# A transformer block with attention and a selective scan: scan states as one stream over four batches, the next batch's scan inputs made during this batch's attention

**Profiler page.** One profiled execution on the slowest core, in us unless ns is written; L12 is line 12 of the kernel. 1 busy time (PEld: TensorE's weight loads), 2 busy tenths in 40 slices (PEclk: granted clock), 3 DMA queues, 4 the chain that ended last, 5 costly groups with the idle time before them and its releaser, 6 DMA issues. The chain is left out here.

```text
span 1408.4 us, 16235 instructions
## 1 busy us (share of the span) xinstructions
PE 1105.4 (78%) x5665; PEld 753.1 (53%) x5665; DVE 1010.7 (72%) x1056; ACT 581.3 (41%) x1195; POOL 604.8 (43%) x130
## 2 busy tenths in 40 slices
PE   5997778698877777897778688977763498999997
PEld 2455564444555444355564344556532387777776
DVE  2448997974689897637997974489979786656545
ACT  2276662215666522166663313766624432111110
POOL 0116976700568774008786820368778200000000
PEclk9997988798889997987888888978875599999999
DMA  6422201014132100422211005122430200202010
GB/s 206 127 47 61 69 31 38 8 58 123 24 91 53 46 15 1 137 69 51 58 45 42 10 4 147 23 61 76 183 146 0 89 10 0 91 0 89 8 53 30
DMA packets 38490, 85.28 MB, mean 61 GB/s; under 512 B 6852, under 2 KB 7124, under 8 KB 36360
## 3 DMA queue, kind: packets, MB, share of 16 engines
q1 hardware_dynamic: 38408, 84.22, 19.7%
HBM read 50.52 MB, written 8.59 MB: 42 GB/s over the span
## 5 line engine op out<-in xcount | busy, mean ns | idle before, releaser
L1144 POOL TENSOR_TENSOR S<-du,Bbc 128x2048 f32<-128x2048 f32 x64 | 442.1, 6911 | 151.6 <-PE ps L669 142.5
L669 PE MATMUL ps<-ident,S 128*128 128x128 f32 x1024 | 182.5, 329 | 171.9 <-DVE yT L890 155.7
L876 DVE TENSOR_TENSOR_SCAN S<-dA,S 128x2048 f32<-128x2048 f32 x64 | 302.2, 4722 | 17.2 <-POOL S L1144 17.2
L669 PEld LDWEIGHTS ps<-ident,S 128*128 128x128 f32 x1024 | 138.7, 168 | 228.6 <-DVE yT L890 104.2
L870 DVE TENSOR_REDUCE nmax<-ps 128x2 f32<-128x256 f32 (+3 forms) x128 | 103.9, 817 | 143.9 <-PE ps L629 138.4
L1067 ACT ACTIVATE dA<-dt,A_c 128x511 f32<-128x511 f32 x256 | 168.3, 716 | 87.8 <-DVE S L876 87.7
L1036 ACT ACTIVATE probs<-ps,nmax 128x128 f32<-128x128 f32 (+3 forms) x256 | 132.4, 525 | 148.4 <-DVE nmax L870 147.6
L890 DVE SCALAR_TENSOR_TENSOR yT<-ps,CT,yT 128x512 f32<-128x512 f32 x240 | 169.0, 739 | 14.8 <-PE ps L669 13.0
L1317 PE MATMUL ps<-xhi,whi 128*128 128x512 f32 x352 | 143.5, 408 | 15.9 <-DVE fa L1413 12.6
L638 PE MATMUL ps<-ident,probs 128*128 128x128 f32 x640 | 117.8, 327 | 39.3 <-ACT probs L1036 38.9
L1317 PE MATMUL ps<-xlo,whi 128*128 128x512 f32 x352 | 142.5, 405 | 0.0
(11 more groups left out here) (120 smaller groups left out, 1809.1 us busy)
## 6 DMA issues: line engine op xcount, KB each, us to landing
heads<-parts SPq DMA_DIRECT2D x192, 128.0 KB
Bbc<-b_rows SPq DMA_DIRECT2D x64, 256.0 KB, 3.2
weights<-in_ffn_w SPq DMA_DIRECT2D x11, 768.0 KB, 11.9
rows<-in_x SPq DMA_DIRECT2D x4, 1024.0 KB, 7.4
residual<-in_x SPq DMA_DIRECT2D x4, 1024.0 KB, 5.6
x_dram<-residual SPq DMA_DIRECT2D x4, 1024.0 KB, 4.2
rows<-x_dram SPq DMA_DIRECT2D x4, 1024.0 KB, 5.2
residual<-x_dram SPq DMA_DIRECT2D x4, 1024.0 KB, 7.3
```

Source lines behind the costliest of these rows:

```text
L669: mm = pe.transpose(cut(ps[:, 6 + t % 2, :], c), cut(S[:, n % SRING, c, :], t), ident[:])
L876: dve.tensor_tensor_scan(flat(S[:, n % SRING, :, :]), flat(dA[:, n % 2, :, :]), flat(S[:, n % SRING, :, :]), 0.0, ALU.mult, ALU.add).then_ ...
L1144: pool.tensor_tensor(S[:, n % SRING, :, :], du[:], Bbc[:, n % BRING, :].unsqueeze(1).broadcast_to([P, KC, SEQ]), ALU.mult).then_inc(dBu_do ...
```

**Starting point.**

- median of 3 runs: 1412.26 us
- profiled execution, span: 1408.4 us
- TensorE busy: 1105.4 us (78%)
- VectorE busy: 1010.7 us (72%)
- ScalarE busy: 581.3 us (41%)
- GpSimd busy: 604.8 us (43%)
- scans (VectorE, L876): 64, 302.2 us busy, median of one 4.42 us
- state products (GpSimd, L1144): 64, 442.1 us busy, mean of one 6.91 us

**Computes.**

```python
# x: (4, 512, 512), ctx: (4, 512, 256), everything float32
h = layernorm(x)
q, k, v = heads(h @ Wq.T + bq), heads(h @ Wk.T + bk), heads(h @ Wv.T + bv)      # 16 heads of 32
s = q @ k.T / sqrt(32); s = where(causal, -inf, s) + alibi
x = x + merge(softmax(s) @ v) @ Wo.T + bo

z = layernorm(x)
c = silu(causal_conv(ctx @ in_proj.T, taps=4) + conv_b)                          # 512 channels
dt_low, B, C = split(c @ x_proj.T, [16, 16, 16])
dt = softplus(dt_low @ dt_proj.T + dt_b)
for l in range(512):                                                             # 16 states a channel
    state = state * exp(dt[l] * A) + (dt[l] * c[l]) * B[l]
    y[l] = state @ C[l]
x = x + (y + D * c) * silu(z)

g = layernorm(x)
x = x + (silu(g @ Wg.T) * (g @ Wu.T)) @ Wd.T                                     # hidden 1408, int weights
```

**Change tried.** All loops over batches are unrolled into one plan of the whole mixer part, and scan states are numbered through, 0 to 63, with their buffers and semaphores. The convolution, dt and softplus of the next batch, and its first norm, stand in pairs 9 to 31 of this batch's attention; u, dt, du and C get a second buffer. The first two states (of 16; one in batch 0) of a batch stand in the turnover before its attention, the last three (4.5 in batch 3) in the turnover behind it, and the others are spread over all 32 pairs. Batch 0 makes its scan inputs wholly before its attention. The rows of the norms and the copy of v move from VectorE to ScalarE; the bias of v is folded into the output bias. The products with v use one PSUM bank instead of two, and the projections inside attention one bank instead of two. Wv and Wo share one tile, which is loaded anew for each use. In the last batch 7 of 11 feed-forward weight blocks are shifted during attention.

```diff
-def scan_steps(first, count):
-    return [("state", divmod(k, 2)) for k in range(first, min(first + count, 2 * STATE))]
-def attention_plan(more):
-    prepare = [["xdbl_out"], ["dt0", "CT"], ["dt_out0", "CT_out", "dt1"], ["dt_out1", "dt2"], ["dt_out2", "dt3"], ["dt_out3", "q2"],
-               ["exp", "q_out2", "k2"], ["ln", "soft0", "k_out2", "q3"], ["soft1", "q_out3", "k3"], ["k_out3"], ["soft2"],
-               ["soft3", "ahead0"], ["ahead1"], ["ahead2"], ["ahead3", "scan"]]
-    steps, k = [], 0
+STATES = BATCH * STATE
+LAST = BATCH - 1
+BEFORE = {0: 2, 1: 4, 2: 4, 3: 4}
+AFTER = {0: 6, 1: 6, 2: 6, 3: 9}
+LATE = {0: [("q", 1)], 1: [("q_out", 1), ("k", 1)], 2: [("k_out", 1), ("q", 2)],
+        3: [("split_hi", 1), ("split_lo", 1), ("q_out", 2), ("k", 2)],
+        4: [("stack0", 1), ("k_out", 2), ("q", 3)], 5: [("q_out", 3), ("k", 3)], 6: [("k_out", 3)], 7: [("stack1", 1)],
+        10: [("split_hi", 2), ("split_lo", 2)], 12: [("stack0", 2)], 15: [("stack1", 2)],
+        18: [("split_hi", 3), ("split_lo", 3)], 20: [("stack0", 3)], 23: [("stack1", 3)]}
+AHEAD = {9: [("xin", 0)], 10: [("xin_out", 0), ("xin", 1)], 11: [("xin_out", 1), ("xin", 2)], 12: [("xin_out", 2), ("xin", 3)],
+         13: [("xin_out", 3), ("conv", 0)], 14: [("conv", 1)], 15: [("conv", 2)], 16: [("conv", 3)], 17: [("u", 0)], 18: [("xdbl", 0)],
+         19: [("xdbl_out", 0), ("dt", 0)], 20: [("dt_out", 0), ("CT", 0)], 21: [("CT_out", 0), ("dt", 1)],
+         22: [("dt_out", 1), ("dt", 2)], 23: [("dt_out", 2), ("dt", 3)], 24: [("dt_out", 3)], 25: [("exp", 0)],
+         26: [("ln", 0), ("soft", 0)], 27: [("soft", 1)], 28: [("load_x", 0), ("soft", 2)], 29: [("soft", 3)], 31: [("stats1", 0), ("rows1", 0)]}
+WEIGHTS_AT = {19: (0,), 20: (1,), 21: (2,), 24: (8,), 25: (3,), 26: (9,), 27: (4,)}
+def half_states(b, first, last):
+    return [("state", b, divmod(k, 2)) for k in range(first, last)]
+def start_plan():
+    steps = [(w, 0, n) for w, n in (
+        ("xin", 0), ("xin_out", 0), ("xin", 1), ("xin_out", 1), ("xin", 2), ("xin_out", 2), ("xin", 3), ("xin_out", 3),
+        ("conv", 0), ("conv", 1), ("conv", 2), ("conv", 3), ("u", 0), ("xdbl", 0), ("stats1", 0), ("rows1", 0), ("xdbl_out", 0),
+        ("dt", 0), ("CT", 0), ("dt_out", 0), ("CT_out", 0), ("dt", 1), ("dt_out", 1), ("dt", 2), ("dt_out", 2), ("dt", 3), ("dt_out", 3),
+        ("exp", 0), ("ln", 0), ("soft", 0), ("xnT", 0), ("soft", 1), ("q", 0), ("k", 0), ("soft", 2), ("soft", 3),
+        ("ahead", 0), ("scan", 0), ("q_out", 0), ("k_out", 0), ("split_hi", 0), ("split_lo", 0), ("stack0", 0), ("stack1", 0), ("ahead", 1),
+        ("v", 0), ("v_out", 0))]
+    states = half_states(0, 0, BEFORE[0])
+    for t in range(1, TT):
+        steps += [("v", 0, t), ("v_out", 0, t)] + states[t - 1:t]
+    return steps + states[TT - 1:]
+def attention_plan(b):
+    states = half_states(b, BEFORE[b], 2 * STATE - AFTER[b])
+    steps, k = [("pair", b, -1), ("load_wo", b, 0)], 0
+    if b < LAST:
+        steps.append(("load_ctx", b + 1, 0))
     for p in range(PAIRS):
-        steps.append(("pair", p))
-        g, i = p // (2 * TT) + 1, p % (2 * TT)
-        if g < GROUPS:
-            steps += {1: [("split_hi", g)], 2: [("split_lo", g)], TT - 1: [("stack", (g, 0))], 2 * TT - 1: [("stack", (g, 1))]}.get(i, [])
-        if p < len(prepare):
-            for name in prepare[p]:
-                steps.append((name.rstrip("0123"), int(name[-1]) if name[-1].isdigit() else 0))
+        steps.append(("pair", b, p))
+        steps += [(w, b, n) for w, n in LATE.get(p, [])]
+        if p == 7 and b == 0:
+            steps.append(("bo", b, 0))
+        if p == 9:
+            steps.append(("add_bo", b, 0))
+        if b < LAST:
+            steps += [(w, b + 1, n) for w, n in AHEAD.get(p, [])]
         else:
-            now = EARLY * (p + 1 - len(prepare)) // (PAIRS - len(prepare)) - k
-            steps += scan_steps(k, now)
-            k += now
-        if p == STATS_AT and more:
-            steps.append(("stats1", 0))
-        if p == ROWS_AT and more:
-            steps.append(("rows1", 0))
+            steps += [("weights", b, m) for m in WEIGHTS_AT.get(p, ())]
+        now = len(states) * (p + 1) // PAIRS
+        steps += states[k:now]
+        k = now
     return steps
-def turnover_plan(old, new):
-    rest = scan_steps(EARLY, 2 * STATE)
-    steps = []
-    if old:
-        steps += [("den", 0), rest[0], ("rec", 0), rest[1]]
-        del rest[:2]
-        for t in range(TT):
-            steps += [("wo", t)] + rest[:1] + ([("weights", t - 1)] if t > 0 and not new else [])
-            del rest[:1]
-        steps += [("stats2", 0)] + rest[:1] + [("rows2", 0)]
-        del rest[:1]
-    elif new:
-        steps += [("stats1", 0), ("rows1", 0)]
-    if not new:
-        cuts = [TT - 1 + (MC - TT + 1) * i // len(rest) for i in range(len(rest) + 1)]
-        rest = [s for i, r in enumerate(rest) for s in [r] + {1: [("z", 0)], 2: [("stats3", 0)], 4: [("rows3", 0)]}.get(i, []) + [("weights", m) for m in range(cuts[i], cuts[i + 1])]]
-    if new:
-        steps.append(("xnT", 0))
-        for m in range(KC):
-            if m not in LATE:
-                steps.append(("q", m))
-            if old:
-                steps += rest[:2]
-                del rest[:2]
-    if old:
-        steps += rest + ([("z", 0)] if new else [])
-    if new and old:
-        steps += [("xin", 0), ("y", 0), ("k", 0), ("gate", 0), ("k", 1), ("conv", 0), ("g", 0)]
-    elif new:
-        steps += [("xin", 0), ("k", 0), ("k", 1), ("conv", 0)]
-    else:
-        steps += [("y", 0), ("gate", 0), ("g", 0)]
-    if new:
-        steps += [("split_hi", 0), ("split_lo", 0), ("stack", (0, 0)), ("stack", (0, 1)),
-                  ("conv", 1), ("v", 0), ("conv", 2), ("v", 1), ("conv", 3), ("v", 2), ("u", 0), ("v", 3), ("xdbl", 0)]
+def turnover_plan(b):
+    s = half_states(b, 2 * STATE - AFTER[b], 2 * STATE)
+    steps = [("pair", b, PAIRS), ("den", b, 0), s[0], ("rec", b, 0), s[1], ("wo", b, 0)]
+    if b == LAST:
+        early = [m for ms in WEIGHTS_AT.values() for m in ms]
+        w = [("weights", b, m) for m in range(MC) if m not in early]
+        return steps + [w[0], ("wo", b, 1), s[2], w[1], ("wo", b, 2), s[3], w[2], ("wo", b, 3), s[4], w[3], ("stats2", b, 0), s[5], ("rows2", b, 0),
+                        ("z", b, 0), ("load_rows", b, 0), s[6], s[7], ("zs", b, 0), ("stats3", b, 0), ("rows3", b, 0), s[8], ("y", b, 0), ("gate", b, 0), ("g", b, 0)]
+    nb = b + 1
+    t = half_states(nb, 0, BEFORE[nb])
+    return steps + [
+        ("wo", b, 1), s[2], ("wo", b, 2), s[3], ("wo", b, 3), ("load_wv", nb, 0), ("xnT", nb, 0), ("stats2", b, 0), s[4], ("q", nb, 0), ("rows2", b, 0),
+        ("k", nb, 0), ("z", b, 0), s[5], ("q_out", nb, 0), ("k_out", nb, 0), ("y", b, 0), ("zs", b, 0), ("split_hi", nb, 0), ("split_lo", nb, 0),
+        ("stack0", nb, 0), ("stack1", nb, 0), ("v", nb, 0), t[0], ("gate", b, 0), ("v_out", nb, 0), ("g", b, 0), ("v", nb, 1), t[1], ("v_out", nb, 1),
+        ("v", nb, 2), t[2], ("v_out", nb, 2), ("v", nb, 3), t[3], ("v_out", nb, 3), ("load_res", nb, 0)]
+def whole_plan():
+    steps = start_plan()
+    for b in range(BATCH):
+        steps += attention_plan(b) + turnover_plan(b)
     return steps
...
-            self.WqT, self.WkT, self.WvT = (user(n, [P, KC, DIM]) for n in ("WqT", "WkT", "WvT"))
-            self.WinT = user("WinT", [P, CC, INNER])
-            self.qk = user("qk", [P, 2, KC, SEQ])
+            self.WqT, self.WkT = (user(n, [P, KC, DIM]) for n in ("WqT", "WkT"))
+            self.qk = user("qk", [P, 2, 2, SEQ])
             self.parts = user("parts", [P, 4, SEQ])
             self.heads = user("heads", [P, 2, 2, 2, SEQ])
-        size = max(MC * CHUNK, 3 * KC * DIM + CC * INNER + (2 * KC + 4 + 2 * 2 * 2) * SEQ)
+            self.WinT = user("WinT", [P, CC, INNER])
+            self.scr = user("scr", [P, KC, SEQ])
+            self.wvo = user("wvo", [P, KC, DIM])
+        size = max(MC * CHUNK, 3 * KC * DIM + CC * INNER + (4 + 4 + 8 + KC) * SEQ)
         with nc.sbuf_tensor("weights", [P, size], F32) as weights:
             self.weights = weights
         self.low = sb("low", [P, size])
...
-    b_rows = nc.dram_tensor("b_rows", (STATE, SEQ), F32, kind="Internal").ap()
+    b_rows = nc.dram_tensor("b_rows", (BATCH, STATE, SEQ), F32, kind="Internal").ap()
...
-    u, dt, du = (sb(n, [P, KC, SEQ]) for n in ("u", "dt", "du"))
+    u, dt, du = ([sb(f"{n}{i}", [P, KC, SEQ]) for i in range(2)] for n in ("u", "dt", "du"))
+    CT = [sb(f"CT{i}", [P, TT, STATE]) for i in range(2)]
     xdb = sb("xdb", [RANK + 2 * STATE, SEQ])
     rT = xdb[0:HEADS, :]
-    CT = sb("CT", [P, TT, STATE])
...
-    xc, th, lnw = S[:, 0, :, :], S[:, 1, :, :], yT[:]
-    tmp = th
+    scr = shared.scr
+    cxT, lnw = scr[:, 0:CC, :], scr
+    def near_one(b):
+        return yT if b == 0 else xn
+    bvr = u[1][:, 0, :]
     ps = stack.enter_context(nc.psum_tensor("ps", [P, 8, SEQ], F32))
...
```

(277 more changed lines are left out.)

791 lines of the change are left out of this document (373 added, 418 removed).

**Effect.** The kernel now needs 9.7% more time.

The change makes the kernel slower: 1551.97 us (median of 4 runs, 1541.42 to 1556.61) against 1413.33 us (median of 4 runs), a ratio of 1.0966 with a 95% interval of 1.0916 to 1.1016. The profiled execution has a span of 1539.5 us, 131 more than before; it is the fastest of the four, 10.6 us under their median, so differences of spans and of medians do not agree to better than that.

What follows compares the result with a forecast made beforehand. No engine was full over a batch; the prediction priced batches by VectorE's work at assumed busy shares. Start 95, batches 242, 2 x 233 and 190 made 993 us; with feed-forward 303, 1296, or 1300 as median, range 1245 to 1355.

Steps and rivals of the forecast that it cites:

- the sum: Whole kernel: 95 + 242 + 2 x 233 + 190 = 993 us for the mixer part, plus 303 feed-forward.
- 8 us a batch for the waits of the one bank: Middle batch: 8 us added for waits of one shared bank and a single product bank, within about 233 us.
- an attention of 157 us at 92% busy VectorE: Attention of a middle batch: some 144 us of VectorE work takes 157 us, 92% being near the dense stretch's 94%.
- The hole of 67 us before a batch's first scan: From first scores to first scan: VectorE works 35 of 67 us; states and next batch's preparation rearranged to fill it.
- the 114 us that attention "had": VectorE work already in attention, 114 us; about 14 of convolution and 18 of 2.5 more states are added.
- VectorE's long operations in series are the way to a slower end, about 1440 us: Pair loop: 32 us added to VectorE all in series, batch near 266 us, kernel about 1440; slower has chance 0.05.
- The first scores come at 95 us: Start: the first batch's softplus stands ahead of its attention, so first scores come at about 95, not 61 us.
- The feed-forward part stays: Feed-forward part after the mixer: unchanged at 303 us.
- A turnover takes about 68 us: Turnover between attentions: keeps 51 us of VectorE work, at 75% busy about 68 us.
- Denser work may lower the granted clock: Mixer part: granted clock only 0.81 to 0.87 already, and denser work may lower it; no size given.

**Why the prediction was wrong.**

The prediction was 1300 us, 112 less than before; measured were 139 more. The main cause is the queue order around a single PSUM bank. The change leaves the projections inside attention one bank instead of two, makes 16 of them in each of three attentions (9 before), and keeps ScalarE's copy out of each behind the exponentials of the next pair. TensorE then waits for the copy before each projection, and scores, maxima and exponentials all wait for the projection behind it. With nothing changed but the place of the copies, the changed kernel fell from 1552 to 1435 us, and of the 139 us 25 were left over the kernel before (1410 beside it). In the kernel before, one bank instead of two cost 91 us, and the copies moved as well left 3. Part of those 91 us goes with a lower granted clock; at one clock (0.69 and 0.68, batch 1) pairs 0 to 8 took 50 us with the copies behind the exponentials and 37 with them moved.

Two terms of the sum failed: 8 us a batch for the waits of the one bank, which were 22 to 24 us, and an attention of 157 us at 92% busy VectorE. The forecast was off by more than the main cause. Of the 252 us between 1300 and 1552, the place of the copies accounts for 117. The other 135 lie mostly in the share of busy time assumed for attention and in the turnovers: without the bank waits an attention of batch 1 took 184 us and its turnover 90, where 157 and 68 were forecast. So the change would not have been faster with the copies in their right place either.

Point by point:

- *The hole of 67 us before a batch's first scan can be filled, because VectorE works for only 35 of them.* The hole was VectorE's; TensorE was busy for 57 of the 67 (29.2 of 33 us over pairs 0 to 8 of batch 1). With the bank waits gone, those eight pairs of the changed kernel take 39 us, of which TensorE is busy for 37: there was little left in them for its part of the states and of more q and k projections. The idle time was real and not free.
- *Attention runs at 92% busy VectorE: 144 us of work in 157.* This step failed. The work was 132 us and the attention of batch 1 took 208, 63% busy. The 92% came from a stretch of the kernel before that had only scores and states, no projections and no long operations between pairs. Without the bank waits it took 184 us, 71% busy. The sum also priced the added work on VectorE alone, and put TensorE's at nothing: over an attention of batch 1 TensorE was busy for 110 us before and for 140 with the bank waits gone (at a granted clock of 0.85 and 0.80), so 30 of the 43 us that this attention is longer are TensorE's own busy time, by the trace. The work itself was a little high: the 114 us that attention "had" were read up to 211 us, 8.5 us past the last row maximum of batch 0, and up to there they are 105; and 114, 14 and 18 are 146, not 144.
- *8 us a batch for the waits of one bank.* This term was mis-sized. Moving the copies gave back 37, 24, 31 and 18 us of attention in the four batches. No row stood behind the 8 us. In the same attentions of the changed kernel TensorE's listed waits before these projections are 24, 22, 24 and 11 us, 80 in all, and none is listed with the copies moved. The rest of the gain is TensorE's busy time, which fell by 13, 2, 10 and 8 us for the same number of matmuls to within 2 a batch: the granted clock went from 0.80 to 0.82 in batch 0, from 0.79 to 0.84 in batch 2 and from 0.81 to 0.85 in batch 3. In batch 1 it stayed at 0.80, and there the 22 us of waits and 2 us of busy time are the 24 us gained. So the waits of the first three batches were 22 to 24 us each, three times the term; a wait cost about its length, and the clock came on top. Why the clock rose in three batches and not in one, no run shows.
- *VectorE's long operations in series are the way to a slower end, about 1440 us.* Named, with the right pattern (work between pairs stretches the loop), but the larger cost was TensorE's queue and not VectorE's, and the time went 112 us beyond it. With the copies moved the batches 0 to 2 took 274, 274 and 270 us and the kernel 1435, close to the 266 and 1440 of that case. With most of the taps, the mask and the product dt*u left out, the kernel took 1526 us, 26 less in a single run, and 15 under the fastest run of the changed kernel. With the copies moved too, 1418. In the last quarter of the attention of batch 1 (52.7 us, 29.3 before) this second cause is the larger one: leaving that work out gave back 5.3 us, moving the copies 2.1, and both 8.3. Softplus steps stand ahead of a row maximum, and TensorE is left waiting, as the changed kernel shows on VectorE, GpSimd and TensorE:

```profile
591.18 6.58 DVE L814 TENSOR_TENSOR dt<-dt,scr 128x2048 f32<-128x2048 f32 x1 [2.49 <-POOL dt L1147]
597.68 0.94 DVE L825 TENSOR_REDUCE nmax<-ps 128x2 f32<-128x768 f32 x1
598.55 5.74 DVE L817 TENSOR_TENSOR du<-dt,u 128x2048 f32<-128x2048 f32 x1
...
591.10 11.03 POOL L1159 TENSOR_TENSOR S<-du,Bbc 128x2048 f32<-128x2048 f32 x2
...
592.25 0.23 PE L637 MATMUL ps<-maskn,identb 128*128 128x128 bf16 x1
599.95 1.54 PE L646 MATMUL ps<-ident,probs 128*128 128x128 f32 x6 [7.46 <-ACT probs L1029]
```

  The scores of this pair were there at 592.5; their maximum starts at 597.7, behind a sum that has nothing to do with it, and TensorE stands for 7.5 us. The sum itself is held up by a GpSimd product that began 0.08 us before it: it takes 6.58 us, and 2.29 in batch 0, where no product runs beside it. The old kernel had these steps too, but between pairs without states.
- *The first scores come at 95 us.* They came at 91. *The feed-forward part stays.* It did, 303 and 302.5 us. *A turnover takes about 68 us.* It was 90, at 76% busy VectorE, where 75% was assumed; its work was 68.5 us and not 51. So of the old 128 us between the attentions of batches 1 and 2, the change did save 38.
- *Denser work may lower the granted clock.* Over the attention of batch 1 it fell from 0.85 to 0.80, most in the last quarter, from 0.94 to 0.70. Moving the copies left those two at 0.80 and 0.70. What the lower clock costs there was not tried.

With the copies moved the kernel is still 1.0175 times as slow as before. By parts, from the traces: 31 us more at the start; 40, 42, 38 and 7 us more in the four attentions; 31, 38, 35 and 27 us less in the four turnovers. In the attention of batch 1 the quarters are 6, 6, 9 and 21 us longer than before. The last one holds 43 us of VectorE work in 51, where it held 27 in 29, at the lower clock named above; leaving out most of the taps, mask and product took 6 of the 21 us. How the rest divides between VectorE's work, its waits for GpSimd and TensorE's clock, no run shows. Nor was the single bank of the products with v tried alone; the trace lists no wait of those products on ScalarE, only 27.8 us of issue time.

**What to carry to other kernels.**

Where engines walk one plan in order, a hole in one engine's time is only worth what the engines that feed it have left: before filling it, look at who else is busy there, and price the added work on every engine of the loop and not on the idle one alone. When buffers used in turn go from two to one, look where in the other engine's queue the buffer is emptied; moved into the step that fills it, the emptying was worth 117 us here. A busy share taken from a stretch with short operations doesn't hold for one in which long ones stand between the links of a chain.

**What the runs showed of the hardware.**

VectorE operations with two SBUF inputs waited for a GpSimd product that had begun before them, short or long: four multiply-adds on 31 columns took 4.87 us beside a GpSimd product of 4.52 us that had begun 0.2 us earlier, and four on 30 columns 0.71 us when none ran. The first of the four took 4.38 us and ended 0.05 us behind the product, the other three 0.24 us each. The Trainium skill (SBUF — State Buffer, Who interferes with whom) says that the second to issue is blocked until the first has finished, and not slowed in proportion; the trace agrees. The additions to y, with one input in PSUM, took 740 ns on average in both kernels. In the kernel before, the 196 of them that ran wholly inside a GpSimd operation of over 1 us took 738 ns, the 36 wholly outside 745.

What a low granted clock costs shows where TensorE is busy nearly all the time: in the kernel before, with one bank and the copies moved, pairs 0 to 8 took 37 us at 0.68 in two batches and 30 us at 0.83 in the other two, with 35.6 and 28.7 us of them busy. In the changed kernel a projection of eight matmuls took 3.70 us at 1.00 and 5.19 us at 0.70.
